# A fused graph-attention layer: early unit loads moved ahead of the feed-forward weights, and every engine's order of work laid out anew

### What is the reference?

```python
def ref(hidden, adjacency, ...):      # hidden 64x128x256, adjacency 64x128x128
    normed = _layernorm(hidden, g1, b1)
    q, k, v = normed @ Wq + bq, normed @ Wk + bk, normed @ Wv + bv   # 8 heads of 32
    logits = einsum('bhnd,bhmd->bhnm', q, k) / sqrt(32) + (2.0 * adj - 1.0)
    weights = softmax(logits, axis=-1) * (0.25 + 0.75 * adj)
    weights = weights / maximum(weights.sum(axis=-1, keepdims=True), 1e-06)
    hidden = hidden + einsum('bhnm,bhmd->bhnd', weights, v) @ Wo + bo
    h2 = _layernorm(hidden, g2, b2)
    return hidden + gelu(h2 @ Wf1 + bf1, approximate=False) @ Wf2 + bf2   # 256 -> 1024 -> 256
```

### What does the change do?

The queue on SyncE loads units 0, 1 and 2 first, each after the one before has landed, and asks for the feed-forward weights after them; later units are asked for in the iteration of their own number, and `adj` and the stores move with the iterations. All 8 `h_lo` parts are computed by GpSimd. Each engine's iteration lists the same other stages in a new order, with other PSUM banks of `flex` in places; most stages stand one iteration later by number, since the iteration now begins at another point of the period, and `LEAD` is 7. The unrolled part is so 8 iterations ahead of the loop instead of 6. The diff of SyncE and GpSimd is whole; of ScalarE, TensorE and VectorE the places named here are shown.

```diff
@@ -34,7 +34,7 @@
     QS = WS * float(HD) ** -0.5
     EXP_SCALE = 1.0 / (WS * WS)
 
-    LEAD = 5
+    LEAD = 7
     assert N == P and T == 512 and UNITS >= LEAD + 5 and FC == 8 and U == 4
     assert abs(GUARD_COL / DEN / (GUARD * (1 + 2.0 ** -8)) - 1) < 1e-3
 
@@ -176,6 +176,10 @@
         def first(u):
             return isinstance(u, int) and u == 0
 
+
+        def early(u):
+            return isinstance(u, int) and u < 3
+
         def steady(engine, iteration):
 
             for i in range(LEAD + 1):
@@ -197,7 +201,6 @@
 
             def store(u, m):
                 w = u * U + 2 * m
-                sp.wait_ge(out_ready, u * 2 + m + 1)
                 sp.dma_start(out[bass.ds(w, 2), :, :].rearrange("b p n -> p b n"),
                              hid[:, bass.ds(w, 2), :]).then_inc(stored, 16)
 
@@ -206,36 +209,42 @@
                          allow_slow_non_contiguous=True).then_inc(gain1_loaded, 16)
             sp.dma_start(ln_cols[:, 1, :], b1.rearrange("(c p) -> p c", p=P),
                          allow_slow_non_contiguous=True).then_inc(gain1_loaded, 16)
-            load_adj(0)
             sp.dma_start(bias_cols[:, 0:2], bq.rearrange("(c p) -> p c", p=P),
                          allow_slow_non_contiguous=True).then_inc(bias_loaded, 16)
             sp.dma_start(bias_cols[:, 2:4], bk.rearrange("(c p) -> p c", p=P),
                          allow_slow_non_contiguous=True).then_inc(bias_loaded, 16)
             sp.dma_start(bv_row[:, :], bv.rearrange("(a n) -> a n", a=1).to_broadcast([P, D])).then_inc(bias_loaded, 16)
-            sp.wait_ge(x_loaded, 16)
-            load_x(1)
+            load_adj(0)
             sp.dma_start(ln_cols[:, 2, :], g2.rearrange("(c p) -> p c", p=P),
                          allow_slow_non_contiguous=True).then_inc(small_loaded, 16)
             sp.dma_start(ln_cols[:, 3, :], b2.rearrange("(c p) -> p c", p=P),
                          allow_slow_non_contiguous=True).then_inc(small_loaded, 16)
             sp.dma_start(bias_cols[:, 4:4 + FC], bf1.rearrange("(c p) -> p c", p=P),
                          allow_slow_non_contiguous=True).then_inc(small_loaded, 16)
+            sp.wait_ge(x_loaded, 16)
+            load_x(1)
             for row, b in ((bo_row, bo), (bf2_row, bf2)):
                 sp.dma_start(row[:, :], b.rearrange("(a n) -> a n", a=1).to_broadcast([P, D])).then_inc(small_loaded, 16)
+            sp.wait_ge(x_loaded, 32)
+            load_x(2)
             sp.dma_start(raw_f1, Wf1.rearrange("(c p) n -> p c n", p=P)).then_inc(w_loaded[4], 16)
             sp.dma_start(raw_f2, Wf2.rearrange("(c p) n -> p c n", p=P)).then_inc(w_loaded[5], 16)
 
             def iteration(i):
-                if live(i - 2) and not first(i - 2):
-                    sp.wait_ge(adj_T, i - 2)
-                    load_adj(i - 2)
-                if not isinstance(i, int) or i + 2 < UNITS:
-                    sp.wait_ge(x_loaded, i * 16 + 32)
-                    load_x(i + 2)
-                if live(i - 5):
-                    store(i - 5, 0)
-                if live(i - 5):
-                    store(i - 5, 1)
+                if live(i - 7):
+                    sp.wait_ge(out_ready, i * 2 - 12)
+                    store(i - 7, 1)
+                if live(i - 3):
+                    past(sp, adj_T, i - 3)
+                    if not first(i - 3):
+                        load_adj(i - 3)
+                if live(i):
+                    past(sp, x_loaded, i * 16)
+                    if not early(i):
+                        load_x(i)
+                if live(i - 6):
+                    sp.wait_ge(out_ready, i * 2 - 11)
+                    store(i - 6, 0)
 
             steady(sp, iteration)
             sp.wait_ge(stored, 16 * (B // 2))
@@ -280,49 +289,54 @@
                 pool.tensor_tensor(h_lo[:, f, :], h32[:, f % 4, :], h_hi[:, f, :], ALU.subtract).then_inc(h_lo_pool, 1)
 
             def iteration(i):
+                if live(i - 6):
+                    pool.wait_ge(h_hi_ready, i * 8 - 43)
+                    h_lo_part(i - 6, 4)
+                    pool.wait_ge(h_hi_ready, i * 8 - 42)
+                    h_lo_part(i - 6, 5)
+                    pool.wait_ge(h_hi_ready, i * 8 - 41)
+                    h_lo_part(i - 6, 6)
+                    pool.wait_ge(h_hi_ready, i * 8 - 40)
+                    h_lo_part(i - 6, 7)
                 if live(i - 5):
                     pool.wait_ge(moments[1], i - 4)
                     inv_std(1, i - 5)
                 if live(i - 4):
                     pool.wait_ge(p_hi_ready, i * 4 - 15)
                     p_lo_part(i - 4, 0)
+                if live(i - 5):
+                    pool.wait_ge(normed[1], i * 2 - 8)
+                    add_bias(1, i - 5)
+                if live(i - 4):
+                    val_lo_part(i - 4, 1)
+                if live(i - 2):
+                    pool.wait_ge(moments[0], i - 1)
+                    inv_std(0, i - 2)
+                if live(i - 4):
                     pool.wait_ge(p_hi_ready, i * 4 - 14)
                     p_lo_part(i - 4, 1)
-                    pool.wait_ge(val_hi, i * 2 - 6)
-                    val_lo_part(i - 4, 1)
                     pool.wait_ge(p_hi_ready, i * 4 - 13)
                     p_lo_part(i - 4, 2)
                     pool.wait_ge(p_hi_ready, i * 4 - 12)
                     p_lo_part(i - 4, 3)
                 if live(i - 5):
-                    pool.wait_ge(normed[1], i * 2 - 8)
-                    add_bias(1, i - 5)
-                if live(i - 3):
-                    if first(i - 3):
-                        pool.wait_ge(small_loaded, 80)
-                    add_bias(0, i - 3)
-                if live(i - 5):
-                    if first(i - 5):
-                        pool.wait_ge(w_made, 6)
                     pool.wait_ge(h_hi_ready, i * 8 - 39)
                     h_lo_part(i - 5, 0)
+                if live(i - 3):
+                    pool.wait_ge(val_hi, i * 2 - 5)
+                    val_lo_part(i - 3, 0)
+                if live(i - 5):
                     pool.wait_ge(h_hi_ready, i * 8 - 38)
                     h_lo_part(i - 5, 1)
                     pool.wait_ge(h_hi_ready, i * 8 - 37)
                     h_lo_part(i - 5, 2)
                     pool.wait_ge(h_hi_ready, i * 8 - 36)
                     h_lo_part(i - 5, 3)
-                    pool.wait_ge(h_hi_ready, i * 8 - 35)
-                    h_lo_part(i - 5, 4)
-                    pool.wait_ge(h_hi_ready, i * 8 - 34)
-                    h_lo_part(i - 5, 5)
-                if live(i - 1):
-                    pool.wait_ge(moments[0], i)
-                    past(pool, normed[0], i * 2 - 2)
-                    inv_std(0, i - 1)
-                if live(i - 3):
-                    pool.wait_ge(val_hi, i * 2 - 5)
-                    val_lo_part(i - 3, 0)
+                if live(i - 2):
+                    if first(i - 2):
+                        pool.wait_ge(small_loaded, 80)
+                    pool.wait_ge(normed[0], i * 2 - 2)
+                    add_bias(0, i - 2)
 
             steady(pool, iteration)
 
@@ -389,138 +403,145 @@
...
+                    act.wait_ge(ff1_done, i * 8 - 44)
+                    gelu(i - 6, 3, flex[0])
...
+                    act.wait_ge(h_lo_pool, i * 8 - 47)
+                    act.wait_ge(ff1_done, i * 8 - 43)
+                    gelu(i - 6, 4, flex[1])
...
+                    act.wait_ge(ff1_done, i * 8 - 40)
+                    act.wait_ge(h_lo_pool, i * 8 - 44)
+                    gelu(i - 6, 7, flex[2])
+                    table_of(ACT.Exp)
+                    act.wait_ge(gelu_done, i * 8 - 40)
+                    h_hi_part(i - 6, 7)
...
-                    act.wait_ge(ff1_done, i * 8 - 32)
-                    act.wait_ge(h_lo_pool, i * 6 - 26)
-                    gelu(i - 5, 7, flex[0])
-                    table_of(ACT.Exp)
-                    act.wait_ge(gelu_done, i * 8 - 32)
-                    h_hi_part(i - 5, 7)
@@ -674,195 +695,181 @@
...
+                if live(i - 4):
+                    pe.wait_ge(norm_T_lo[0], i * 2 - 6)
+                    if live(i - 6):
+                        pe.wait_ge(norm_T_lo[1], i * 2 - 11)
+                    elif live(i - 4):
+                        pe.wait_ge(norm_T_lo[0], i * 2 - 6)
+                    qk_piece(i - 4, 0, flex[0])
...
+                if first(i - 1):
+                    shift_in_biases()
+                if live(i - 4):
+                    pe.wait_ge(shift_rows_ready, i * 2 - 7)
+                    logits(i - 4, 0)
...
+                if live(i - 6):
+                    past(pe, gelu_done, i * 8 - 40)
+                    ff2_piece(i - 6, 0, 0, flex[2])
+                if live(i - 4):
+                    pe.wait_ge(logit_moved, i * 4 - 14)
+                    rough_logits(i - 4, 1)
+                if live(i - 3):
+                    pe.wait_ge(normed[0], i * 2 - 4)
+                    past(pe, val_sum, i * 2 - 6)
```

(308 more changed lines are left out.)

524 lines of the change are left out of this document (143 added, 381 removed).

### What did one profiled run look like?

How to read it: one execution, slowest core, us unless ns; L and a number is a source line. 1 busy time by engine, 2 the same in 40 slices (tenths; PEclk the granted TensorE clock), 3 DMA queues, 4 the chain that set the end, 5 groups by cost and what they waited for, 6 DMA issues and landing times.

```text
span 731.2 us, 20756 instructions
## 1 busy us (share of the span) xinstructions
PE 683.1 (93%) x8596; PEld 486.4 (67%) x8596; DVE 528.8 (72%) x955; ACT 529.7 (72%) x845; POOL 460.3 (63%) x361
## 2 busy tenths in 40 slices
PE   4688599999999999999999999999999999999996
PEld 3366368676676767667676766767686767767655
DVE  4578989787786868778687877778696877677411
ACT  5265878687786867778686877869686878768661
POOL 3045586767567676756757676666777775757640
PEclk9869899999999999999999999999999999999998
DMA  7501010100101010010101001000001000000000
GB/s 227 158 11 46 1 45 17 50 21 19 43 29 43 14 57 14 14 43 29 43 25 47 14 14 43 29 16 30 17 16 31 17 16 17 30 1 31 2 29 30
DMA packets 31153, 25.24 MB, mean 35 GB/s; under 512 B 3840, under 2 KB 30848, under 8 KB 31104
## 3 DMA queue, kind: packets, MB, share of 16 engines
q1 hardware_dynamic: 30016, 23.48, 10.3%
q10 hardware_dynamic: 1088, 1.05, 0.4%
HBM read 16.13 MB, written 8.39 MB: 34 GB/s over the span
## 4 chain that ended last, share of the span: by engine, by line
PE 79%; DVE 12%; ACT 3%; issue 3%; DMA 2%; SPq 1%; POOL 0%; DVEq 0%; ACTq 0%
PE flex L543 39%; PE flex L669 22%; PE mixed L543 5%; DVE h_lo L979 3%; DVE shift L943 3%; PE logit L621 3%; PE flex L570 3%; DMA hid<-in_x 2%; PE flex L643 2%; PE mixed L636 2%; PE logit L613 1%; DVE v L939 1%; DVE hid L976 1%; PE mixed L531 1%; PE logit L601 1%
## 5 line engine op out<-in xcount | busy, mean ns | idle before, releaser
L277 POOL TENSOR_TENSOR p_lo<-p,p_hi 128x1024 f16<-128x1024 f32 x64 | 148.3, 2327 | 58.1 <-ACT p_hi L379 58.1
L280 POOL TENSOR_TENSOR h_lo<-h,h_hi 128x512 f16<-128x512 f32 x96 | 110.0, 1160 | 74.6 <-ACT h_hi L389 71.1
L669 PE MATMUL flex<-wf_hi,h_hi 128*128 128x256 f16 x512 | 140.6, 275 | 13.2 <-DVE h_lo L979 13.1
L669 PE MATMUL flex<-wf_lo,h_hi 128*128 128x256 f16 x512 | 140.3, 274 | 0.0
L669 PE MATMUL flex<-wf_hi,h_lo 128*128 128x256 f16 x512 | 140.3, 274 | 0.0
L385 ACT ACTIVATE h<-flex,bias_folded 128x512 f32<-128x512 f32 x128 | 87.9, 687 | 60.1 <-PE flex L543 58.3
L543 PE MATMUL flex<-nT_hi,wf_hi 128*128 128x512 f16 x256 | 97.2, 380 | 2.9 <-DVE hid L983 1.6
L543 PE MATMUL flex<-nT_hi,wf_lo 128*128 128x512 f16 x256 | 97.0, 379 | 0.0
L543 PE MATMUL flex<-nT_lo,wf_hi 128*128 128x512 f16 x256 | 97.0, 379 | 0.0
L948 DVE TENSOR_TENSOR e<-logit,adjT 128x1024 f32<-128x1024 f32 x64 | 75.4, 1219 | 26.4 <-PE logit L621 26.4
L272 POOL TENSOR_TENSOR v_lo<-v,v_hi 128x512 f16<-128x512 f32 x32 | 47.7, 1490 | 65.4 <-ACT v_hi L369 65.4
(11 more groups left out here) (124 smaller groups left out, 1724.5 us busy)
## 6 DMA issues: line engine op xcount, KB each, us to landing
hid<-in_x SPq DMA_DIRECT2D x16, 512.0 KB, 4.5
out<-hid SPq DMA_DIRECT2D x32, 256.0 KB, 2.2
adj_sb<-in_adj SPq DMA_DIRECT2D x16, 256.0 KB, 2.8
h_hi<-in_L_gnn_Wf SPq DMA_DIRECT2D x1, 1024.0 KB, 6.8
h_lo<-in_L_gnn_Wf SPq DMA_DIRECT2D x1, 1024.0 KB, 9.3
h<-in_L_gnn_Wq ACTq DMA_DIRECT2D x1, 256.0 KB, 4.4
h<-in_L_gnn_Wk ACTq DMA_DIRECT2D x1, 256.0 KB, 6.2
h<-in_L_gnn_Wv ACTq DMA_DIRECT2D x1, 256.0 KB, 6.6
```

Source lines behind the costliest of these rows:

```text
L277: pool.tensor_tensor(p_lo[s][:, :], p32[s][:, :], p_hi[s][:, :], ALU.subtract).then_inc(p_lo_ready, 1)
L280: pool.tensor_tensor(h_lo[:, f, :], h32[:, f % 4, :], h_hi[:, f, :], ALU.subtract).then_inc(h_lo_pool, 1)
L669: mm = pe.matmul(dst[:, jj * D:(jj + 1) * D], lhs, rhs, start=(f == 0 and n == 0), stop=(f == FC - 1 and n == 2))
```

### What were the times without the change?

| | before |
|---|---|
| median of 3 runs | 730.95 us |
| profiled execution | 733.26 us, span 731.2 us |
| TensorE busy | 683.1 us (93%), 8596 matmuls |
| VectorE busy | 528.8 us (72%) |
| ScalarE busy | 529.7 us (72%) |
| GpSimd busy | 460.3 us (63%) |
| mean granted TensorE clock | 0.978 |
| chain that ended last | TensorE 79%, VectorE 12%, ScalarE 3% |
| GpSimd, one `h_lo` part | 1160 ns |

### What was expected?

The prediction took TensorE to bound the kernel, busy 683.1 of 731.2 us, with only its idle time to win. Its terms, 730.95 - 9 (loop) - 3 (start) + 1 (end), gave 720 us, between 712 and 730.

### Did it help?

Run time went down by 2.3%.

The changed kernel takes 713.09 us, the median of 4 runs (711.93 to 715.25), against 730.23 us for the kernel before, here over 4 runs (728.57 to 731.42): ratio 0.9768, 95% interval 0.9745 to 0.979. That is 17.1 us less. The profiled execution took 711.93 us, with a span of 710.1 us.

The account below looks back on a forecast made before the run.

Parts of the forecast that it names:

- The sum: Whole kernel: 730.95 - 9 - 3 + 1 = 720 us, from the loop, the start and the end.
- The premise that only TensorE's idle time can be won: Whole kernel: TensorE is busy 683.1 of 731.2 us, so only its idle time, some 48 us, can be won.
- The loop, forecast 9 us: Loop: TensorE's 8 waits for low halves of hidden activations, 8.9 us in all, go; 9 us less.
- The step that failed: Loop: VectorE's last low-half part, 367.25 to 368.89, comes behind its own maximum, reduction and residual work.
- the rival, a wait coming up elsewhere behind GpSimd's longer queue: Per unit: TensorE waits 1 us or more elsewhere, time 736 us; chance of slower 0.12.
- GpSimd would come to 497 us of busy time: GpSimd: two more parts per unit, 1.16 us each, add 32 us to its 460 busy.
- The start, forecast 3 us: Start: third unit's load, put ahead of the weights, lands some 5 us earlier than 22.61; 3 us less.
- the claim that the other idle time of the start stays: Start: other TensorE idle time up to 98 us is the unfilled pipeline and stays, unit dependencies being as long.
- The rival named for the start: Start: first unit's low halves behind the third's statistics make TensorE wait; time 736 us, chance of slower 0.12.
- The end, forecast 1 us more: End: GELU and low halves alternate with few matmuls; all eight parts on one engine add 1 us.
- The effect that was named: End: having all eight low-half parts on one engine adds 1 us.
- What the sum had at nothing: End: the sum has only the 1 us added there, with no term for a gain from the new order.

### Why was the prediction right, and where its reasons were not?

**The sum.** 720 us was predicted and 713.09 measured, inside the range of 712 to 730. Faster was right, the size was 17.1 us instead of 11. Of the sum's three terms, that of the loop had the right size by the wrong mechanism, that of the start was too small, and that of the end had the wrong sign for the change as a whole. The premise that only TensorE's idle time can be won was too narrow as well: in the profiles 6.5 of 21.1 us are busy time, the same 8596 matmuls at a mean granted clock of 0.988 instead of 0.978.

**The loop, forecast 9 us.** The size was right and the mechanism wrong. TensorE did stop waiting for the low halves of the hidden activations (8.9 us in 8 waits before, one for each unit in the loop, none after), and the period fell from 42.25 to 41.10 us. But the prediction said that VectorE, whose last such part ran from 367.25 to 368.89 us, was late behind its own maximum, reduction and residual, and that giving the last two parts to GpSimd would end it. The main cause of the measured outcome is a collision: in the loop VectorE's last `h_lo` part (the last low half of a unit's hidden activations) started 0.04 us after GpSimd's low half of v and so took 1.63 us instead of 0.69, and TensorE waited for it. With one wait added on GpSimd, which puts v_lo behind that part, and nothing moved, the kernel took 721.75 us against 729.72, 8.0 us less; with the loop written out and nothing else it took 720.80, since VectorE then starts 0.05 us ahead. Giving the two parts to GpSimd in the old order gave 730.58 against 729.72, nothing: TensorE then waited 0.56 us per unit for normalised rows, behind GpSimd's longer chain of work. The step that failed is the reading of those 1.64 us as a queue: it is more than twice the 0.69 us that the same part takes in the iterations outside the loop of the same trace, and the prediction did not ask why. The 9 us came out right by luck in so far as they were simply TensorE's idle time, which any remedy that ends the wait gives back. The prediction named the rival, a wait coming up elsewhere behind GpSimd's longer queue, and in the old order that rival is what happens. The new order escapes it: with GpSimd's other work elsewhere, the last part ends at 354.35 us and is needed at 355.63. That GpSimd would come to 497 us of busy time was wrong too, it came to 461.9: in the new order its low halves of v take 1.12 us each instead of 1.49 in the mean, and the offsets 0.20 instead of 0.56. With the two parts given to it in the old order it was busy for 487.6.

**The start, forecast 3 us.** The mechanism was right, the size too small. The third unit lands at 16.9 us instead of 22.6. With that load alone put ahead of the feed-forward weights the old kernel took 724.62 us, 5.1 less; with it alone put back the changed kernel took 717.16, 4.1 more. The term took TensorE's idle time before one product, 3.3 us, as the whole gain, while VectorE waited 5.6 us in that place; with the load alone moved the first store came 3.8 to 4.8 us earlier than in the three other kernels of the old order with the late load, 6.7 earlier than in the profile of the kernel before. So the claim that the other idle time of the start stays was too strict. That every later step of the first units stands behind VectorE is the likely reason; how much of the gain is the clock, which differs between these profiles, is not shown. The rival named for the start is there too: in the changed kernel the first unit's low halves stand behind the third unit's statistics, and TensorE's first q product comes at 19.68 us instead of 17.14. Against the kernel before that is made good: v's and k's products follow with a stop of 0.35 us and end at 29.1 us, where k's alone ended at 30.2.

**The end, forecast 1 us more.** Wrong in sign for the change as a whole: TensorE was idle for 7.3 us in the last 104 us instead of 10.2 in the last 108. The effect that was named is real: with the two parts given to GpSimd and nothing else moved, the last stretch was 109.1 us and TensorE idle for 11.1 of them, 0.6 to 0.9 more than in the other kernels of the old order with the same clock there. What the sum had at nothing is the gain of the new order there, which outweighs it; no run separates its parts.

**The account.** The collision and the late load removed together, in the old order, give 716.01 us against 729.43: 13.4 of the 17.1 us. The remaining 2.9 us to 713.09 belong to the rest of the change, and are hardly clear of the noise; the traces put them in the steady part and at the end, 1.6 of the 6.6 us between the two profiles are the last 84 matmuls at a higher granted clock, and no run isolates the rest. That both gains are in the changed kernel too is shown by a run for the load, the 4.1 us; for the collision it rests on the trace, where no `h_lo` part is VectorE's any more and TensorE has no wait in the loop.

### What carries over to other kernels?

When a wait stands at the end of an instruction, compare that instruction's own length with its other occurrences in the same trace before blaming the queue ahead of it: here 1.63 against 0.69 us was 0.94 of the 1.12 us that TensorE waited. Then look at what GpSimd started just before it, and make the order certain with a wait or another place, on the side that has time to spare; a wait added on GpSimd was worth 8.0 us of 730. A load that only a later unit needs is urgent if an engine's fixed order puts its first reader ahead of the current unit's work.

### What did the hardware show that was not expected?

- Two engines that start 0.04 us apart change places between loop and unrolled code. By the traces the register operations of the loop (0.07 to 0.09 us on VectorE's queue) were enough to cost 1.1 us in each of 8 iterations; with the loop written out the kernel took 8.9 us less.
- The collision is not a sharing of speed: the first one is not slowed (0.69 or 1.12 us), the second one ends 0.94 us late on VectorE or 0.51 on GpSimd. Nor is it quite one after the other: from the first start to the last end both together take 1.67 us either way, and 0.69 and 1.12 are 1.81.
- The last 84 matmuls took 9.36 us at a granted clock of 1.00 in the last 22 us, the level of 2.4 GHz, and 10.9 to 11.0 where the mean there was 0.91 or 0.92, some of it at the level of 1.2 GHz, in kernels whose last microseconds had the same work. The old order with the early load had 9.36, the same with the added wait 11.00; the traces do not show what decides it.
